# A cross-attention and expert kernel: output projection and router behind the first expert tile, and other engines for the splits of queries, keys and weights

## The chip, the cores and the metric

The kernel runs on one core of a Trainium2 chip. The metric is the device time of the execution in microseconds (us), lower is better. The engines of the core are named as the profile names them: PE (TensorE, matrix products; PEld are its weight loads), DVE (VectorE), ACT (ScalarE), POOL (GpSimd) and SP (SyncE, which here only issues transfers). Each engine works through its own list of instructions in order; semaphores make one wait for another.

## The reference

Eight batches of 256 tokens with 128 features go through cross-attention (16 heads of 8 features) and a layer of eight experts. Everything is float32.

```python
x = x + mha(layernorm(x), ctx, ctx)          # softmax over 256 keys, 16 heads, then @ Wo + bo
n = layernorm(x)
probs = softmax(n @ Wr + br)                 # 8 experts, the two largest are kept
h = relu(einsum('bsh,ehd->bsed', n, W1) + b1)        # 256 hidden features per expert
y = einsum('bsed,edh->bseh', h, W2) + b2
x = x + einsum('bseh,bse->bsh', y, cw)       # cw: the two kept probabilities, else 0
```

## The kernel before

**Precision by splitting.** Products of float32 accuracy are made of several products of a faster format (fp32r). A matrix is split into a high part (a copy rounded to fp32r) and a low part (the whole minus the high part). Expert products take three passes: high by high, high by low, low by high. Queries and keys are split too and their parts are stacked on partitions by transfers (`stack`, six of 128 KB a batch), so that one product of 32 rows holds all terms. Row 3 of each such stack of queries is the negated row maximum, so that the product already has the maximum subtracted; the transfers of it are called shifts (`shift`, two of 16 KB a batch, one for each half of the heads).

**Beats.** The work is a pipeline over the eight batches. A beat `t` does four heads of one batch; a batch enters every four beats. The tables at the top of the file give each stage of batch n the beat 4n plus an offset: row maxima at 0 to 3 (`maxima`: PE makes scores in a rotating set of three banks `turn_bank`, DVE reduces them to `negm`), shifts at 2 and 4, scores and exponentials at 3 to 6 (PE to `s_bank`, ACT `exponentials` to `probs`), values at 4 to 7 (PE to `o_bank`), heads at 7, output projection with residual (wo) at 8, second normalisation and transposes at 9 and 10, router at 10, transposed router weights at 11, the hidden tiles of the experts at 12 to 15 (four of sixteen tiles a beat) and the down tiles one beat later. Batches count from 0. Batches 4 to 7 (`later`) get their queries and keys projected at offset -8 and split and stacked at -7; batches 1 to 3 (`early`) do this in beats 0 to 2 already.

**Order in a beat.** Each engine has one function with a loop over beats and the order is written out by hand. PE in a beat: first pair of scores and maxima, values, transposes, second pair of scores and maxima, output projection or router where the beat has one, then four times (hidden tile, down tile), then transposes and projections of a later batch. A hidden tile goes through PE (`hidden`, L1324, three products), DVE (`gate`, L1009: bias, relu and router weight in one), ACT (`first_part`, L772: the high part) and POOL (`second_part`, L677: the low part) back to PE (`down`, L1337). The hidden tiles and the maxima share the three `turn_bank` buffers, so PE waits for DVE to have read a bank two or three uses back. DVE does maxima first, then residual or router work, then the four gates. ACT does its second exponentials first, then the four high parts, then normalisations, then the next beat's exponentials.

**Around the change.** ACT takes queries and keys from the bank with the bias (`q_whole`, `k_whole`, one buffer each), makes the high parts (L886, L887), and POOL makes the low parts (L689). ACT splits both expert weights into high parts, two pieces a beat in beats 5 to 8 (L788), POOL follows with the low parts in beats 6 to 9 (L623). POOL also spreads the bias of the experts to `b1_cols` (L613), which PE needs for four sums (`bias_sum`, L1301) in beats 3 to 6. The shifts of batches 0 and 1 are issued by ACT (L780), the others by SP (L541). `keep_busy` are products on PE whose result nobody uses. At the end (`ending`, `ENDING` is beat 35) the last batch has its own places between tiles.

## Time and profile before

| | |
|---|---|
| time of three runs | 262.13, 262.22 and 264.1 us, median 262.22 us |
| the profiled execution | 265.23 us, its span 263.4 us |
| PE busy (weight loads) | 232.6 us (180.6 us) |
| DVE, ACT, POOL busy | 190.8, 179.8, 158.3 us |
| mean granted clock of PE | 0.966 of full |

The span runs from the first to the last recorded instruction, the time has 1.8 us around it. A PE that is busy 88% of the span is not one at its peak, since its instructions overlap and their ends are modelled. The profile shows three stages: set-up and attention alone up to 75.7 us, the full pipeline of attention and experts up to about 227 us, and the last two batches' experts.

### The profile page before, as it was taken

The numbers are of one execution on the slowest core, as the hardware profiler recorded it, in microseconds if no ns is written. First come the engines' busy times: TensorE is split into PE (matmuls) and PEld (weight loads), VectorE is DVE, ScalarE is ACT, GpSimd is POOL, SyncE is SP. The second block draws the span as 40 slices with busy tenths as digits, with TensorE's granted clock in tenths as the row PEclk, the third lists the DMA queues.
The fourth block names the chain that finished last, engine by engine and source line by source line (L and its number), as shares of the span: only waits on it lengthen the run. The fifth ranks groups of instructions, "written<-read, shape, count | busy, mean of one in ns | idle before, by whom it ended". The sixth has DMA issues, their size and how long they took to land.

```text
span 263.4 us, 6250 instructions
## 1 busy us (share of the span) xinstructions
PE 232.6 (88%) x2192; PEld 180.6 (69%) x2192; DVE 190.8 (72%) x482; ACT 179.8 (68%) x453; POOL 158.3 (60%) x335
## 2 busy tenths in 40 slices
PE   6785887885989899989999999999999989988993
PEld 6663354553557687767777876777677767987992
DVE  7567566865667778777867887778787655886983
ACT  4377369886648786888587857786778677574651
POOL 6677514598317884688457946684658426365351
PEclk9999599998589999999999999999999999999999
DMA  5476513104150314130513040005002200200200
GB/s 173 146 222 230 166 45 117 30 2 135 35 177 2 123 41 167 42 122 5 162 33 131 6 162 22 2 7 161 20 6 53 114 20 4 81 0 25 80 22 20
DMA packets 15679, 20.49 MB, mean 78 GB/s; under 512 B 2640, under 2 KB 12832, under 8 KB 15520
## 3 DMA queue, kind: packets, MB, share of 16 engines
q1 hardware_dynamic: 14704, 19.63, 23.2%
q10 hardware_dynamic: 944, 0.46, 0.6%
q8 instruction: 18, 0.29, 0.5%
q14 instruction: 13, 0.11, 0.2%
HBM read 11.89 MB, written 1.11 MB: 49 GB/s over the span
## 4 chain that ended last, share of the span: by engine, by line
PE 57%; ACT 17%; DVE 9%; POOL 6%; issue 5%; DMA 2%; SPq 1%; ACTq 1%; POOLq 0%
PE turn_bank L1324 15%; PE y_bank L1337 12%; PE o_bank L1358 9%; PE s_bank L1383 7%; PE misc L1193 6%; ACT probs L796 5%; ACT g_hi L772 3%; DVE negm L996 2%; ACT x2n L766 2%; PE o_bank L1337 2%; DMA Qs<-shift_rows 1%; SPq L471 1%; PE misc L1280 1%; DVE g_t L1009 1%; ACT shift_rows L776 1%
## 5 line engine op out<-in xcount | busy, mean ns | idle before, releaser
L996 DVE TENSOR_REDUCE negm<-turn_bank 128x2 f32<-128x512 f32 x128 | 82.5, 687 | 42.3 <-PE turn_bank L1389 42.1
L677 POOL TENSOR_TENSOR g_lo<-g_t,g_hi 128x256 fp32r<-128x256 f32 x104 | 74.4, 739 | 21.0 <-ACT g_hi L772 20.8
L796 ACT ACTIVATE probs<-s_bank 128x512 f32<-128x512 f32 x128 | 68.5, 586 | 16.1 <-PE s_bank L1383 15.0
L772 ACT ACTIVATE g_hi<-g_t 128x256 fp32r<-128x256 f32 x128 | 51.3, 416 | 35.7 <-DVE g_t L1009 34.9
L1009 DVE SCALAR_TENSOR_TENSOR g_t<-turn_bank,b_neg,cw_b 128x256 f32<-128x256 f32 x128 | 56.4, 477 | 10.3 <-PE turn_bank L1324 9.4
L1383 PE MATMUL s_bank<-Qs,Ks 32*128 32x256 f32 x256 | 35.5, 342 | 11.2 <-ACT probs L796 8.8
L1324 PE MATMUL turn_bank<-x2T_hi,w_hi 128*128 128x256 f32 x128 | 40.6, 317 | 1.0 <-DVE g_t L1009 0.9
L1383 PEld LDWEIGHTS s_bank<-Qs,Ks 32*128 32x128 f32 x256 | 21.4, 193 | 25.3 <-ACT probs L796 15.3
L1358 PE MATMUL o_bank<-probs,v_pad 128*32 128x256 f32 x512 | 36.9, 408 | 0.0
L1324 PE MATMUL turn_bank<-x2T_hi,w_lo 128*128 128x256 f32 x128 | 35.8, 280 | 0.0
L1324 PE MATMUL turn_bank<-x2T_lo,w_hi 128*128 128x256 f32 x128 | 35.7, 279 | 0.0
L1389 PE MATMUL turn_bank<-Ks,Qs 32*128 32x256 f32 x256 | 34.0, 330 | 0.7 <-DVE negm L996 0.6
L1337 PE MATMUL y_bank<-g_hi,w_lo 128*128 128x256 f32 x112 | 31.7, 283 | 0.7 <-DVE g_lo L1071 0.7
L1337 PE MATMUL y_bank<-g_lo,w_hi 128*128 128x256 f32 x112 | 31.4, 280 | 0.0
L1337 PE MATMUL y_bank<-g_hi,w_hi 128*128 128x256 f32 x112 | 31.4, 280 | 0.0
L1324 PEld LDWEIGHTS turn_bank<-x2T_hi,w_hi 128*128 128x128 f32 x128 | 24.0, 188 | 4.4 <-DVE g_t L1009 1.6
L1324 PEld LDWEIGHTS turn_bank<-x2T_lo,w_hi 128*128 128x128 f32 x128 | 24.2, 189 | 0.0
L1324 PEld LDWEIGHTS turn_bank<-x2T_hi,w_lo 128*128 128x128 f32 x128 | 24.1, 188 | 0.0
L597 POOL TENSOR_TENSOR neg_mean<-mv,minus_one 128x2 f32<-128x2 f32 x16 | 3.1, 195 | 34.1 <-DVE mv L990 33.1
L1389 PEld LDWEIGHTS turn_bank<-Ks,Qs 32*128 32x128 f32 x256 | 21.5, 194 | 1.6 <-DVE negm L996 1.0
L1337 PEld LDWEIGHTS y_bank<-g_hi,w_lo 128*128 128x128 f32 x112 | 21.0, 188 | 1.0 <-DVE g_lo L1071 0.9
L1358 PEld LDWEIGHTS o_bank<-probs,v_pad 128*32 128x32 f32 x512 | 13.9, 113 | 11.0 <-issue 2.1
(171 smaller groups left out, 418.2 us busy)
## 6 DMA issues: line engine op xcount, KB each, us to landing
cw_b<-cw_scratch SPq DMA_DIRECT2D x6, 768.0 KB, 5.3
cw_b<-cw_scratch SPq DMA_DIRECT2D x10, 256.0 KB, 3.6
Ks<-k_hi SPq DMA_DIRECT2D x16, 128.0 KB, 2.1
Qs<-q_hi SPq DMA_DIRECT2D x14, 128.0 KB, 2.1
x_all<-in_x_dram SPq DMA_DIRECT2D x8, 128.0 KB, 3.1
Ks<-k_lo SPq DMA_DIRECT2D x8, 128.0 KB, 2.1
Qs<-q_lo SPq DMA_DIRECT2D x8, 128.0 KB, 2.1
cw_b<-in_L_ffn_W_dram SPq DMA_DIRECT2D x1, 1024.0 KB
```

Source lines behind the costliest of these rows:

```text
L677: pool.tensor_tensor(g_lo[:, n % G_BUFS, :], g_t[:, n % G_BUFS, :], g_hi[:, n % G_BUFS, :].bitcast(F32), ALU.subtract).then_inc(g_lo_ready ...
L766: act.activation(dst[:, t, :], x_all[:, NT * b.n + t:NT * b.n + t + 1, :], ACT.Identity, bias=nmr[:, ln, t:t + 1], scale=rstd[:, ln, t:t + ...
L772: act.activation(g_hi[:, n % G_BUFS, :], g_t[:, n % G_BUFS, :], ACT.Copy).then_inc(g_hi_ready, 1)
L796: act.activation(probs[:, h % P_BUFS, :, :], s_bank[h % 2][:, :, :], ACT.Exp, scale=EXP_SCALE).then_inc(p_ready, 1)
L996: dve.tensor_reduce(negm[:, b.par, :, maxima_head(b, h)], scores_bank(b, h), AX.X, ALU.max, negate=True).then_inc(negm_ready, 1)
L1009: dve.scalar_tensor_tensor(g_t[:, n % G_BUFS, :], hidden_bank(b, n), b1_neg[:, n:n + 1], cw_b[:, b.par, e, :], op0=ALU.max, op1=ALU.mult)\
L1193: return pe.transpose(dst, src, ident[0:src.shape[0], 0:src.shape[0]])
L1324: last = pe.matmul(hidden_bank(b, n), w[:, n, :], xT[:, b.par, :], start=k == 0, stop=k == 2)
L1337: last = pe.matmul(y_of(b), w[:, n, :], g[:, n % G_BUFS, :], start=n == 0 and k == 0, stop=n == TILES - 1 and k == 2)
L1358: last = pe.matmul(o_bank[cols, g, :], padded[:, head // 2, 16 * j:16 * j + 32], probs[:, n % P_BUFS, k, :], start=j == 0 and k == 0, stop ...
L1383: last_s = pe.matmul(s_bank[j][:, t, :], Ks[s.buf][rows, quad, t * P:(t + 1) * P], Qs[s.buf][rows, quad, :], start=True, stop=True)
L1389: last_m = pe.matmul(scores_bank(m, k + j)[:, t, :], Qs[m.buf][rows, quad, t * P:(t + 1) * P], Ks[m.buf][rows, quad, :], start=True, stop= ...
```

## The change

On PE, the output projection and the router stand behind the first hidden and down tile of their beat, not ahead of the four. DVE gates the first tile ahead of residual or router work, and in the loop of a beat a second one behind it; ACT makes the first high part ahead of the router's exponentials, and POOL the first low part ahead of the router weights. The value projection of batches 1 to 3 stands behind the second pair of scores.

Queries and keys of batches 1 to 3 are written whole to six free slots of `g_t` by ACT and split by POOL, high and low part. Those of batches 4 to 7 are written by ACT as high parts straight from the bank, and DVE makes the low parts from the bank. POOL makes both parts of the second expert weight; ACT keeps the high parts of the first, one piece a beat. The shifts of batches 0 and 1 are issued by SP, and the stacks of batches 2 and 3 are issued in beats 5 and 7. DVE splits the first queries ahead of normalising batch 1, and 4 of the 18 idle products in the set-up are gone.

```diff
-SPLITS, SPLIT_HI_FROM, SPLIT_LO_FROM = 4, 5, 6
+SPLITS, SPLIT_W1_FROM = 4, 6
+WEIGHT_PARTS = {4: (0,), 5: (1,), 6: (2,), 7: (3,), 8: (4, 5), 9: (6,), 10: (7,)}
-BUSY_IDENT, BUSY_LOADS, BUSY_STACK, BUSY_BEATS = 6, 4, 8, 2
+BUSY_IDENT, BUSY_LOADS, BUSY_STACK, BUSY_BEATS = 6, 2, 6, 2
...
# SP
-            stack(Batch(1))
-            stack(Batch(2))
+            stack(Batch(1), lambda: shift(Batch(0), 0))
             load_hidden()
             for t in beats:
                 if t == SCORES + 2:
                     sp.wait_ge(p_ready, HG + 1)
-                    stack(Batch(EARLY - 1))
+                    stack(Batch(2))
+                if t == SCORES + 4:
+                    stack(Batch(3))
...
# POOL
+            def split_weights(k):
...
+                if k < SPLITS:
+                    pool.tensor_copy(w_hi[:, rows, :], w_in[:, rows, :]).then_inc(w2_hi_ready, 1)
...
             def query_key_low(b):
-                pool.wait_ge(qk_hi_ready, 2 * b.n)
...
+                for whole, hi in zip(whole_of(b), (q_hi, k_hi)):
+                    pool.tensor_copy(hi[:, b.par, :], whole).then_inc(qk_early_hi, 1)
+                pool.wait_ge(qk_early_hi, 2 * b.n)
...
-                b = early(t, 1)
-                if b:
-                    query_key_low(b)
                 if t == 1:
                     pad_values(3)
+                if t == 2:
+                    spread_b1()
+                if t in range(EARLY - 2):
+                    query_key_low(Batch(t + 1))
+                if t == 0:
+                    pad_values(2)
+                if t == 3:
+                    query_key_low(Batch(EARLY - 1))
                     query_rows(3)
+                h, hq = experts(t, HIDDEN)
+                if h:
+                    second(h, QUAD * hq)
                 b = before_last(t, ROUTER)
                 if b:
                     combine_weights(b)
-                b = later(t, STACK)
-                if b:
-                    query_key_low(b)
...
# DVE
+            def query_key_low(b):
+                dve.wait_ge(qk_hi_ready, 2 * (b.n - EARLY + 1))
+                for n, (hi, lo) in enumerate(((q_hi, q_lo), (k_hi, k_lo))):
+                    dve.scalar_tensor_tensor(lo[:, b.par, :], qk_bank(b)[:, n * S:(n + 1) * S], bqk[:, n:n + 1],
+                                             hi[:, b.par, :].bitcast(F32), op0=ALU.add, op1=ALU.subtract)\
+                       .then_inc(qk_late_lo, 1)
...
-            first_normalise(Batch(1))
             dve.wait_ge(q0_hi_ready, 1)
             first_low(s_bank[1][:, 0, :], 0, q_hi, q_lo, q0_lo_ready)
+            first_normalise(Batch(1))
...
+                h, q = experts(t, HIDDEN)
+                if h:
+                    gate(h, QUAD * q)
                 b = before_last(t, CONTEXT)
                 if b:
                     residual(b)
...
+                if h:
+                    gate(h, QUAD * q + 1)
+                b = later(t, STACK)
+                if b:
+                    query_key_low(b)
...
# PE
-                b = before_last(t, CONTEXT)
-                if b:
-                    output_projection(b)
-                b = before_last(t, ROUTER)
-                if b:
-                    router(b)
...
                 for k in range(QUAD):
                     if h:
                         hidden(h, QUAD * hq + k)
                     if d:
                         down(d, QUAD * dq + k)
+                    if k == 0:
+                        b = before_last(t, CONTEXT)
+                        if b:
+                            output_projection(b)
+                        b = before_last(t, ROUTER)
+                        if b:
+                            router(b)
                     ending(t, k + 1)
```

The queue of SP in beats 0 to 5, before. (`cw_b` holds the expert weights while they are loaded, `c_cur` a context.)

```order
L471 DMA Qs<-q_hi 32x4x256 [waits qk_hi_ready,k_rows_ready,q_rows_ready]
L471 DMA Qs<-q_hi 32x4x256
L471 DMA Ks<-k_hi 32x4x256 x2
L471 DMA Qs<-q_lo 32x4x256 [waits qk_lo_ready]
L471 DMA Ks<-k_lo 32x4x256
L500 DMA cw_b<-in_L_ffn_W_dram 128x512 x4
L458 DMA c_cur<-in_ctx_dram 128x256 [waits inT_ps]
L471 DMA Qs<-q_hi 32x4x256 [waits k_rows_ready,qk_hi_ready,q_rows_ready,p_ready]
L471 DMA Qs<-q_hi 32x4x256
L471 DMA Ks<-k_hi 32x4x256 x2
```

And with the change:

```order
L477 DMA Qs<-q_hi 32x4x256
L477 DMA Ks<-k_hi 32x4x256 x2
L555 DMA Qs<-shift_rows 4x4x256 [waits shift0_ready]
L477 DMA Qs<-q_lo 32x4x256 [waits qk_lo_ready]
L477 DMA Ks<-k_lo 32x4x256
L506 DMA cw_b<-in_L_ffn_W_dram 128x512 x4
L464 DMA c_cur<-in_ctx_dram 128x256 [waits inT_ps]
L555 DMA Qs<-shift_rows 4x4x256 [waits shift1_ready]
L477 DMA Qs<-q_hi 32x4x256 [waits k_rows_ready,qk_early_hi,q_rows_ready,p_ready]
L477 DMA Qs<-q_hi 32x4x256
```

The transfer of the first shift is new and stands between the high and the low parts of batch 1; the four of the first expert weight and a context come ahead of the stack of batch 2, and the second shift of batch 0 stands behind them.

POOL in beats 1 to 3, before (`b_cols` is `b1_cols`):

```order
L689 TENSOR_TENSOR q_lo<-q_whole,q_hi 128x256 [waits qk_hi_ready]
L689 TENSOR_TENSOR k_lo<-k_whole,k_hi 128x256
L681 MEMSET v_pad 128x1024
L683 MEMSET v_pad 128x32 [waits v_zero]
L592 MEMSET Qs 128x1024
L689 TENSOR_TENSOR q_lo<-q_whole,q_hi 128x256 [waits qk_hi_ready]
L689 TENSOR_TENSOR k_lo<-k_whole,k_hi 128x256
L609 MEMSET b_cols 128x256
L613 COPY b_cols<-b_in 128x4 [waits b1_zero,w2_loaded]
L613 COPY b_cols<-b_in 128x4 x7
L638 CAST negm_parts<-negm 128x4x4 [waits negm_ready]
```

And with the change:

```order
L717 CAST q_hi<-g_t 128x256 [waits stacked0,qk_whole_ready]
L717 CAST k_hi<-g_t 128x256
L720 TENSOR_TENSOR q_lo<-g_t,q_hi 128x256 [waits qk_early_hi]
L720 TENSOR_TENSOR k_lo<-g_t,k_hi 128x256
L624 MEMSET b_cols 128x256
L628 COPY b_cols<-b_in 128x4 [waits b1_zero,w2_loaded]
L628 COPY b_cols<-b_in 128x4 x7
L659 CAST negm_parts<-negm 128x4x4 [waits negm_ready]
L661 TENSOR_TENSOR negm_parts<-negm,negm_parts 128x4x4 [waits parts1_hi]
L717 CAST q_hi<-g_t 128x256 [waits stacked1,qk_whole_ready]
L717 CAST k_hi<-g_t 128x256
L720 TENSOR_TENSOR q_lo<-g_t,q_hi 128x256 [waits qk_early_hi]
```

The bias is spread ahead of the split of batch 3, which has moved behind the second shift's split, and each split has two copies more.

DVE in a projection beat and the router beat behind it, before:

```order
L1009 SCALAR_TENSOR_TENSOR g_t<-turn_bank,b_neg,cw_b 128x256 [waits cw1_b_ready,z_ready] x4
L996 TENSOR_REDUCE negm<-turn_bank 128x2 [waits m_ready] x4
L1021 TENSOR_TENSOR logits<-misc,br_b 128x16 [waits router_ps]
L1024 MAX top<-logits 128x8 [waits logits_ready]
L1025 MAX top<-logits 128x8
L1029 TENSOR_TENSOR shifted<-logits,top 128x16 [waits top_ready]
L1031 MAX_INDEX top_i<-top,logits 128x8
L1032 MAX_INDEX top_i<-top,logits 128x8
L1038 CAST top_f<-top_i 128x16 [waits top_i_ready]
L1042 TENSOR_TENSOR chosen<-expert_no,top_f 128x16 [waits top_f_ready]
L1042 TENSOR_TENSOR chosen<-expert_no,top_f 128x16
```

And with the change:

```order
L1031 SCALAR_TENSOR_TENSOR g_t<-turn_bank,b_neg,cw_b 128x256 [waits cw1_b_ready,z_ready] x2
L1105 SCALAR_TENSOR_TENSOR q_lo<-misc,bqk,q_hi 128x256 [waits qk_hi_ready]
L1105 SCALAR_TENSOR_TENSOR k_lo<-misc,bqk,k_hi 128x256
L1031 SCALAR_TENSOR_TENSOR g_t<-turn_bank,b_neg,cw_b 128x256 [waits cw1_b_ready,z_ready] x2
L1018 TENSOR_REDUCE negm<-turn_bank 128x2 [waits m_ready] x4
L1031 SCALAR_TENSOR_TENSOR g_t<-turn_bank,b_neg,cw_b 128x256 [waits cw1_b_ready,z_ready]
L1043 TENSOR_TENSOR logits<-misc,br_b 128x16 [waits router_ps]
L1046 MAX top<-logits 128x8 [waits logits_ready]
L1047 MAX top<-logits 128x8
L1051 TENSOR_TENSOR shifted<-logits,top 128x16 [waits top_ready]
L1053 MAX_INDEX top_i<-top,logits 128x8
```

Two subtractions stand behind the second gate of the projection beat, and in the router beat one gate stands ahead of the router's operations.

## Rows read from the trace of the kernel before

**Rows 1.** Windows by stage: span, busy us of each engine (instructions), granted clock, DMA share, GB/s.

```profile
24.50:75.70 51.20, 41.21 (x407) 24.39 (x408) 32.57 (x75) 35.37 (x81) 27.48 (x66) 0.83 0.29 95
64.50:74.70 10.20, 9.64 (x74) 5.27 (x78) 5.51 (x16) 5.49 (x15) 3.19 (x11) 0.50 0.32 112
75.70:227.00 151.30, 142.75 (x1441) 112.88 (x1439) 114.97 (x301) 113.05 (x293) 97.29 (x197) 1.00 0.20 63
```

**Rows 2.** Waits, 75.7 to 227 us: who waited for whom, us in total, times, longest.

```profile
PE s_bank L1383 <- ACT probs L796: 3.1, 6, 0.9
PE misc L1280 <- ACT x2T_hi L822: 2.8, 6, 0.6
PE misc L1221 <- ACT shift_rows L776: 1.9, 6, 0.3
```

**Rows 3.** Timeline of 155 to 162 us: start, us, engine, instruction, idle before.

```profile
156.99 1.65 DVE L1009 SCALAR_TENSOR_TENSOR g_t<-turn_bank,b_neg,cw_b 128x256 f32<-128x256 f32 x4
...
160.04 1.06 ACT L796 ACTIVATE probs<-s_bank 128x512 f32<-128x512 f32 x2
...
161.15 0.19 PEld L1383 LDWEIGHTS s_bank<-Qs,Ks 32*128 32x128 f32 x2 [0.88 <-ACT probs L796]
```

**Rows 4.** Timeline, batches before beat 3: ACT, then weight loads of the beat.

```profile
23.48 0.47 ACT L878 ACTIVATE q_whole<-s_bank,bqk 128x256 f32<-128x256 f32 x1 [1.25 <-POOL k_lo L689]
...
24.52 0.18 PEld L1383 LDWEIGHTS s_bank<-Qs,Ks 32*128 32x128 f32 x1 [1.17 <-issue]
```

**Rows 5.** Chain that ended last, 24 to 36 us: start, us, what.

```profile
26.94 1.05 POOL b_cols L613 x8
...
28.03 1.89 PE y_bank L1301 x8
...
33.48 1.86 DMA Qs<-shift_rows
```

**Rows 6.** The same chain, 47 to 55 us.

```profile
49.31 2.78 POOL x_all L672 x4
52.09 2.47 POOL w_lo L623 x2
```

**Rows 7.** ACT and the DMA queue of SP, 38 to 66 us, timeline.

```profile
39.06 1.15 ACT L788 ACTIVATE w_hi<-cw_b 128x512 fp32r<-128x512 f32 x2
...
59.30 1.19 SPq L471 DMA_DIRECT2D Qs<-q_hi  x2
...
63.11 0.63 SPq L541 DMA_DIRECT2D Qs<-shift_rows  x1
...
65.06 0.28 PEld L1383 LDWEIGHTS s_bank<-Qs,Ks 32*128 32x128 f32 x1 [0.99 <-DMA Qs<-shift_rows]
```

**Rows 8.** Timeline at 78.01 us, first expert beat.

```profile
78.01 0.38 PE L1324 MATMUL turn_bank<-x2T_hi,w_hi 128*128 128x256 f32 x1 [0.88 <-DVE g_t L1009]
```

**Rows 9.** Timeline of 109 to 114 us: VectorE in a projection beat.

```profile
110.74 1.39 DVE L1009 SCALAR_TENSOR_TENSOR g_t<-turn_bank,b_neg,cw_b 128x256 f32<-128x256 f32 x3
112.35 0.49 DVE L1009 SCALAR_TENSOR_TENSOR g_t<-turn_bank,b_neg,cw_b 128x256 f32<-128x256 f32 x1 [0.23 <-PE turn_bank L1324]
```

**Rows 10.** A small VectorE operation at 64 and at 117 us, and POOL beside it.

```profile
63.90 0.78 DVE L1029 TENSOR_TENSOR shifted<-logits,top 128x16 f32<-128x16 f32 x1
...
63.92 0.73 POOL L629 TENSOR_TENSOR x2T_lo<-x2T,x2T_hi 128x256 fp32r<-128x256 f32 x1
...
117.34 0.17 DVE L1029 TENSOR_TENSOR shifted<-logits,top 128x16 f32<-128x16 f32 x1
```

**Rows 11.** GpSimd groups of the page: busy, mean ns, idle before.

```profile
L623 POOL TENSOR_TENSOR w_lo<-cw_b,w_hi 128x512 fp32r<-128x512 f32 x8 | 10.0, 1270 | 0.0
...
L689 POOL TENSOR_TENSOR q_lo<-q_whole,q_hi 128x256 fp32r<-128x256 f32 x7 | 5.1, 731 | 2.7 <-ACT k_hi L887 2.7
...
L638 POOL CAST negm_parts<-negm 128x16 fp32r<-128x16 f32 x16 | 3.7, 228 | 21.9 <-DVE negm L996 21.9
```

**Rows 12.** Weight loads in the ending, timeline.

```profile
233.10 0.20 PEld L1193 LDWEIGHTS misc<-ident,x2n 128*128 128x128 f32 x2 [0.69 <-issue]
```

116 lines of the change are left out of this document (62 added, 54 removed).

## The prediction

> **What bounds the kernel now.** I read the busy shares by stage first, then the waits, then the chain that ended last and the timeline at the places that the change touches. The windows [rows 1] show the first two of three stages, and a part of the first. From 24.5 to 75.7 us no engine is full (PE 41.2 of 51.2 us, and part of that at half clock); from 75.7 to 227 us PE is busy 142.8 of 151.3 us. The 8.5 us that PE lacks there have owners [rows 2]: 3.1 us for exponentials, 2.8 us ahead of the router, 1.9 us ahead of the output projection. The last two are what the new order on PE aims at.
>
> But a wait on PE is worth its length only if nothing else is as late. In beats 24 and 25 [rows 3] DVE does the four gates, behind the residual, from 156.99 to 158.64; ACT follows with high parts and normalisation, begins the exponentials at 160.04, and only then can PE go on, at 161.15, after 0.88 us of waiting. PE is there *ahead* of the chain DVE, ACT, exponentials. Saving 0.3 us earlier in the beat only makes that 0.88 longer.
>
> In the first stage the chain is one of small things in turn. Beat 3 starts at 24.52, where ACT had waited 1.25 us for POOL's low part, since there is one buffer of whole queries [rows 4]. Then POOL spreads the bias (26.94), and PE's first sum waits for it and takes 1.89 us; later a shift's transfer ends 1.86 us after 33.48 [rows 5]. From 49.31 to 54.56 the chain is POOL alone [rows 6]. At 59.30 SP begins six transfers of a stack, the shift stands behind them at 63.11, and PE resumes at 65.06 [rows 7].
>
> **The set-up: gains.** All times are shifts of the start of later beats.
>
> - Beats 0 to 2. The 1.25 us wait goes (six slots instead of one buffer), ACT does two copies less a batch, and the value projection no longer stands ahead of the second scores. Against it, the first queries' split ahead of batch 1's normalisation costs some 0.2 us. Behind the old wait there is already the first shift, now in SP's queue. Ends 0.8 and 2.5; I take 1.6, the wait and a little.
> - Beat 3. POOL spreads the bias ahead of batch 3's split. From the scores at 24.52 to the sum at 28.03 are 3.5 us, of which two sets of scores and the exponentials between them (1.06 us for a pair, [rows 3]) need about 2.1: 1.4 are waiting. The sum itself (1.89 us) then lies beside the second exponentials, for about 0.6 of it. Ends 1.0 and 2.6; I take 2.0.
> - Beat 4. The clock was 0.83 over the 51.2 us, so 17 us of it ran at half; 10.2 us are the later stretch [rows 1], some 7 us fell elsewhere. The sum of eight products at 28.03, long for its size, and beat 4 behind it are the likely place. A denser PE may keep the clock for part of it: about half of 1.89 us. Ends 0 and 0.9; I take 0.6.
> - Beats 5 to 7. ACT loses the high parts of the second expert weight (two pieces 1.15 us, [rows 7], ahead of the exponentials of beat 6) and half of the first weight's in each beat, and the issuing of shifts. Ends 1.15 (one pair) and 2.9 (all on the path); I take 1.5.
> - POOL from 49.31: four bias additions, 2.78 us, and 2.47 us for two low parts. In place of the two stand one copy and one low part.
> - Beat 10. High parts come straight from the bank, one pass of ACT less (about 0.8 us), so SP starts its six transfers earlier, and with them the shift: 0.9. Ends 0.3 and 1.5.
> - Beat 12. PE waits 0.88 us for the first gate, which stands behind the residual [rows 8]. With the gate in front this goes, though the value projection then waits for the second gate: 0.6, ends 0 and 0.9.
>
> The price of POOL's copies is in no row. The nearest are its 16-column cast at 0.228 us and the subtraction of 256 columns at 0.731 us [rows 11], so a 256-column copy lies between them, a 512-column one between 0.228 and 1.27 us. I take 0.5 and 0.75. Six and four of them are 6.0 us more for POOL, and batches 4 to 7 take 8 subtractions of 0.73 off it. POOL waited 21.9 us for maxima over the whole span [rows 11], so the early copies lie beside such waits; if they cost the upper end, that cover is gone (second rival). At my value the piece from 52.09 takes 2.0 instead of 2.47 us, and with the slightly later split ahead of it I count 0.2.
>
> The Trainium skill (GPSIMD Engine Reference, Engine selection) says that work with one input runs roughly at the engine's line rate and work with two inputs about half as fast. No run here shows a wide copy; by that page it would be near half of the subtraction, and the sum hardly moves.
>
> Sum of gains: 1.6 + 2.0 + 0.6 + 1.5 + 0.2 + 0.9 + 0.6 = 7.4 us. Ends: about 3 and 12.
>
> **The full pipeline: losses.** Output projection and router: 12 waits, 4.7 us in all [rows 2]; by the reading of rows 3 they are worth 0. Ends 0 and 4.7.
>
> Low parts on DVE. In a projection beat the four gates take 1.39 and 0.49 us with gaps for PE between [rows 9], 2.1 us from 110.74 to 112.84, where four in a row take 1.65 [rows 3]: 0.45 us are free. Two subtractions of the gate's form cost 0.47 each, 0.95 together; 0.5 us are left over. They stand ahead of the third gate; behind it wait PE's next scores (the banks), ACT's high parts, normalisation and exponentials, the chain that is already level with PE. Three such beats (13, 17, 21): 1.5 us. The fourth, beat 9, has no gates and is ruled by POOL. Ends 0 and 2.9.
>
> Router beats. One gate stands in front, so ACT and POOL get a tile while DVE does its small operations. The one with both inputs in SBUF took 0.78 us at 63.90 beside a POOL subtraction of 0.73 us, and 0.17 us alone [rows 10]. The new order puts a POOL subtraction beside `chosen` in each router beat from 14 to 34, six times. Ends 0 and 0.61 each. POOL begins about when `shifted` is done, and about half overlaps: 0.3 each, 1.8 us.
>
> The Trainium skill (SBUF — State Buffer, Who interferes with whom) speaks against this order: a DVE instruction with two SBUF inputs and a GpSimd one that reads SBUF exclude each other for a whole instruction. The trace at 64 us agrees (0.78 against 0.17 us). By the rule the full 0.61 us could be lost each time, 1.9 us more than my sum.
>
> The ending. Heads and residual of the last batch now stand behind two gates, not one: about 0.5 us each (0.49, [rows 9]). PE waited 0.69 us for the normalised last batch already [rows 12], so there is no slack for it: 1.0 us. Ends 0 and 2.
>
> Sum of losses: 1.5 + 1.8 + 1.0 = 4.3 us. Net gain 3.1 us. The profiled execution took 265.23 us (its span 263.4), 3.0 us above the median of 262.22; against its own time the sum gives 262.1, against the median **259.1 us**.
>
> **The rivals.**
>
> *More is gained (256.0 us, chance 0.22).* From 64.5 to 74.7 us PE had a granted clock of 0.50 and was busy 9.64 of 10.2 us [rows 1]. It fell after a stretch of waits, the last one 0.99 us for the shift [rows 7]. If those waits shrink and the stretch goes, up to 4.8 us of products are saved; exponentials and maxima need some of it, so 3. For it: the change shortens exactly those waits. Against it: the beats before stay thin on PE.
>
> *The start's gain is given back (262.2 us, 0.19).* POOL's ten copies cost 0.73 and 1.27 us: 9.5 us, 3.5 more than I counted. From beat 4 POOL has no pause before 52.09, so nearly all of it arrives at the second normalisation and the maxima's split of beat 9. 3.1 less 3.1 is no change. Against: a copy has one input. The same time comes out if the second shift of batch 0 lands late behind 1 MB of expert weight in SP's queue.
>
> *Slower: DVE becomes the ring's bound (266 us, 0.14).* Place: beats 13 to 34, between second maxima and last gate. Price: 3 x 0.95 for the low parts, 6 x 0.61 beside POOL, 2 in the ending: 8.6 us, against 3 to 7 us of gain in the start: up to 5 slower, 4 taken. It decides from about 1.2 us a batch on in six batches. For: DVE's chain is the late one in rows 3. Against: DVE is busy only 115 of 151.3 us [rows 1], and PE paces the gates of other beats.
>
> **The numbers.** Forecast 0.45, its own range 256.5 to 261.5. 1% is 2.6 us and about what a measurement of this kernel can tell from no change. Below 259.6 lie 0.27 of the forecast's 0.45, 0.22 of the first rival and 0.03 of the second: 0.52 faster. Within 1% (to 264.8): 0.18, 0.15, and 0.02 of the last: 0.35. Slower: 0.13. The range goes from 253.5 (first rival with more from the start) to 264.0, leaving out most of the last rival and a little below.
>
> **What will show it.** The span to beat 13's first scores should be 7 us shorter, with no `q_whole` wait, the sum of beat 3 starting before 27 us and the shift ahead of beat 11 issued 8 us earlier. PE's waits at router and projection should be gone and its wait for exponentials longer by about as much. `chosen` should be longer in router beats. The forecast is wrong if POOL's copies are near 0.73 us, if the low clock goes, or if the stage of the full pipeline gets shorter.

## The result: 0.8% faster, where 1.2% was forecast

The changed kernel takes 261.86 us in the median of 20 executions (259.28 to 267.23), the kernel before 263.18 us in 20 (261.88 to 265.59). The ratio is 0.9923, with an interval of 0.9895 to 0.9951: 2.0 us faster by the ratio, 1.3 us by the medians. I had forecast 3.1 us. (The ratios leave out executions that are more than 1.5% above the fastest of their kernel; the medians and the ranges have them all.) The profiled execution of the changed kernel took 261.77 us (span 260.0, mean granted clock 0.986), almost its median; that of before, 265.23 us, was 2 us above its own. So the pair of traces shows a difference of 3.4 us, of which a part is the one execution of before.

The start of the scores of each beat, taken from PE's first product for the row maxima (from beat 32 on, from its first product into `s_bank`), gives the place. This is worked out from the traces (us per stretch; "first" is the start of beat 0, and "34-end" ends with the last instruction):

```
kernel             first   0-2     3     4   5-7   8-9    10    11    12    13 14-15 16-17  13-33  34-end
before             12.95 11.61  5.30  5.75 12.52  9.73  7.21  5.86  9.17  5.57 13.40 13.53 135.33  47.96
changed            13.38 10.27  3.37  4.38 12.14  9.57  6.47  5.66  8.14  6.40 13.63 13.52 136.86  49.74
```

Up to beat 13 the changed kernel gains 6.7 us, loses 1.5 in beats 13 to 33, and 1.8 behind. In these two kernels the last two columns are at full clock but for the very end. Over all traces below they repeat to 0.1 us for the same code there, but for e1 and e12, whose half clock reaches up to beat 13. The stretches up to beat 12 depend on where half clock falls and on when one transfer lands, which are findings below.

PE's waits from 69 to 222 us of the changed kernel (who waited for whom: us in total, times, longest):

```profile
PE s_bank L1421 <- DVE g_t L1031: 4.6, 10, 0.8
PE s_bank L1421 <- ACT probs L821: 4.5, 8, 1.0
PE misc L1231 <- POOL cw L684: 1.0, 1, 1.0
PE turn_bank L1362 <- DVE g_t L1031: 1.0, 1, 1.0
```

Against [rows 2] (whose 1.9 us at the projection counts six waits from 75 us on; from 75.7 us they are five and 1.7 us): the waits ahead of router and projection (4.7 us) are gone, that for exponentials grew from 3.1 to 4.5, and 4.6 us of waiting for gates and 1.0 for the combined weights are new. The wait of the first expert beat [rows 8] is still 1.0 us. The groups that answer to [rows 10] and [rows 11], in the page and the groups by shape (busy, mean ns of one, idle before):

```profile
L1060 DVE CAST top_f<-top_i 128x16 f32<-128x16 uint32 x8 | 2.6, 325 | 0.3
L1064 DVE TENSOR_TENSOR chosen<-expert_no,top_f 128x16 f32<-128x16 f32 x16 | 2.1, 173 | 0.3
L640 POOL CAST w_hi<-cw_b 128x512 fp32r<-128x512 f32 x4 | 2.4, 608 | 0.0
L717 POOL CAST k_hi<-g_t 128x256 fp32r<-128x256 f32 x3 | 1.2, 403 | 0.0
```

GpSimd's copies cost 0.40 and 0.61 us (I took 0.5 and 0.75). `chosen` is as long as before (0.173 against 0.176 us); it is the conversion ahead of it, `top_f`, that grew. Here is the same group before:

```profile
L1038 DVE CAST top_f<-top_i 128x16 f32<-128x16 uint32 x8 | 1.4, 176 | 0.3
```

### The profile page after: what moved, and what is told of

Its sections match the earlier page's. It is cut to its first block, busy times and chain, and to the rows that moved or that the text cites. A ratio compares the mean times of both kernels' runs of the same rounds, so it can differ in the third digit from the quotient of the medians.

```text
span 260.0 us, 6220 instructions
## 1 busy us (share of the span) xinstructions
PE 228.4 (88%) x2184; PEld 178.3 (69%) x2184; DVE 194.7 (75%) x490; ACT 174.4 (67%) x435; POOL 157.9 (61%) x337
## 4 chain that ended last, share of the span: by engine, by line
PE 51%; DVE 18%; ACT 13%; issue 7%; POOL 6%; DMA 3%; POOLq 0%; DVEq 0%; ACTq 0%; SPq 0%
PE turn_bank L1362 11%; PE s_bank L1421 8%; PE y_bank L1375 8%; PE o_bank L1396 7%; DVE negm L1018 5%; ACT probs L821 5%; PE misc L1231 5%; DVE g_t L1031 4%; ACT g_hi L803 3%; PE turn_bank L1427 2%; PE o_bank L1375 2%; ACT x2n L797 2%; PE y_bank L1347 1%; POOL w_lo L644 1%; DMA cw_b<-cw_scratch 1%
## 5 line engine op out<-in xcount | busy, mean ns | idle before, releaser
L1018 DVE TENSOR_REDUCE negm<-turn_bank 128x2 f32<-128x512 f32 x128 | 82.5, 687 | 32.8 <-PE turn_bank L1427 32.6
L803 ACT ACTIVATE g_hi<-g_t 128x256 fp32r<-128x256 f32 x128 | 52.2, 418 | 43.2 <-DVE g_t L1031 41.9
L821 ACT ACTIVATE probs<-s_bank 128x512 f32<-128x512 f32 x128 | 68.5, 586 | 13.9 <-PE s_bank L1421 13.4
L1421 PE MATMUL s_bank<-Qs,Ks 32*128 32x256 f32 x256 | 34.5, 332 | 16.0 <-ACT probs L821 8.3
L1362 PE MATMUL turn_bank<-x2T_hi,w_hi 128*128 128x256 f32 x128 | 41.3, 323 | 1.0 <-DVE g_t L1031 1.0
L1396 PE MATMUL o_bank<-probs,v_pad 128*32 128x256 f32 x512 | 35.1, 393 | 0.0
L1427 PE MATMUL turn_bank<-Ks,Qs 32*128 32x256 f32 x256 | 33.1, 321 | 0.0
L1375 PE MATMUL y_bank<-g_hi,w_hi 128*128 128x256 f32 x112 | 31.4, 280 | 0.0
L1375 PE MATMUL y_bank<-g_lo,w_hi 128*128 128x256 f32 x112 | 31.4, 280 | 0.0
L1427 PEld LDWEIGHTS turn_bank<-Ks,Qs 32*128 32x128 f32 x256 | 20.9, 187 | 1.5 <-DVE negm L1018 1.0
L1375 PEld LDWEIGHTS y_bank<-g_hi,w_hi 128*128 128x128 f32 x112 | 21.1, 188 | 0.0
```

The lines of the kernel that those rows point to most:

```text
L803: act.activation(g_hi[:, n % G_BUFS, :], g_t[:, n % G_BUFS, :], ACT.Copy).then_inc(g_hi_ready, 1)
L821: act.activation(probs[:, h % P_BUFS, :, :], s_bank[h % 2][:, :, :], ACT.Exp, scale=EXP_SCALE).then_inc(p_ready, 1)
L1018: dve.tensor_reduce(negm[:, b.par, :, maxima_head(b, h)], scores_bank(b, h), AX.X, ALU.max, negate=True).then_inc(negm_ready, 1)
L1362: last = pe.matmul(hidden_bank(b, n), w[:, n, :], xT[:, b.par, :], start=k == 0, stop=k == 2)
L1375: last = pe.matmul(y_of(b), w[:, n, :], g[:, n % G_BUFS, :], start=n == 0 and k == 0, stop=n == TILES - 1 and k == 2)
L1396: last = pe.matmul(o_bank[cols, g, :], padded[:, head // 2, 16 * j:16 * j + 32], probs[:, n % P_BUFS, k, :], start=j == 0 and k == 0, stop ...
```

## The experiments

Three parts can be told apart: the **set-up**; the **split** of later queries and keys straight out of the bank, with low parts on DVE; and the **order** of the pipeline and the ending. I first took them apart, then halved the order, then put together what paid. Each median is given beside one of the kernel before that was measured with it. A kernel is named by the first part of its label (e2 is `e2_order_back`). "Ratio" is against the kernel before, with its 95% interval. The beats of all traces, as above:

```
kernel             first   0-2     3     4   5-7   8-9    10    11    12    13 14-15 16-17  13-33  34-end
e4_setup_only      12.39 10.26  3.37  4.38 12.16  9.58  7.18  5.24  7.48  5.58 13.40 13.53 135.32  48.05
e2_order_back      14.81 10.26  3.37  5.74 11.88  9.56  6.42  4.95  7.48  5.90 13.40 13.86 136.26  47.98
e3_low_pool        12.34 10.27  3.38  4.38 12.15  9.57  7.18  5.10  8.70  6.06 13.63 13.19 135.83  49.76
e1_ending          12.49 10.26  3.37  4.39 12.14  9.57  6.43  4.84  9.43  9.01 13.52 13.51 139.32  48.65
e5_order_only      12.81 11.63  5.41  5.61 12.51  9.71  7.22  5.55  6.86  6.08 13.61 13.19 135.80  49.73
e6_wo_late         12.34 10.26  3.37  4.43 12.63  9.58  6.42  4.43  7.27  6.40 13.39 13.52 135.78  47.92
e9_router_late     12.36 10.27  3.37  4.45 12.13  9.58  6.45  5.60  7.83  5.90 13.62 13.87 137.33  48.67
e7_low_last        14.80 10.27  3.37  5.83 12.15  9.57  6.42  4.87  7.48  5.56 13.41 13.54 135.28  47.96
e8_best            15.15 11.37  4.23  5.76 11.89  9.57  6.43  4.44  7.24  6.07 13.41 13.19 134.85  47.99
e15_best_again     12.70 10.27  3.37  4.44 12.14  9.58  6.46  4.52  7.40  6.07 13.44 13.19 134.83  47.98
e12_w2_act         12.69 10.26  3.37  4.39 12.03  9.62  6.44  5.66  9.80  5.66 13.39 13.18 134.39  47.91
e11_bias_late      15.11 11.42  7.35  5.75 12.14  9.57  6.42  4.46  6.86  6.08 13.41 13.19 134.79  47.97
e13_beats_busy     12.44 10.27  3.38  4.55 12.14 12.16  6.13  4.70  6.87  6.06 13.39 13.19 134.81  47.98
e10_more_busy      12.89 10.26  3.37  4.42 12.59  9.57  6.42  4.46  6.96  6.05 13.40 13.19 134.79  48.01
e14_start_busy     12.32 10.27  3.37  5.71 12.14  9.57  6.43  4.88  7.87  6.07 13.44 13.19 134.83  47.97
e16_both_busy      12.64 10.44  3.38  4.37 11.89 10.61  6.14  4.70  6.86  6.07 13.40 13.18 134.84  47.98
```

In e1 the clock is at half from 71.4 to 81.6 us, and that is its beat 13 of 9.01 us; in e12 from 71.0 to 74.4.

### The parts: set-up alone, order alone, order back

Set-up alone is the changed kernel with its order and its split undone. Its edit, in the part of ACT that takes later batches' queries and keys (the low parts go back to GpSimd behind the combination of weights, the order as in the kernel before):

```diff
-                for n, hi in enumerate((q_hi, k_hi)):
-                    dst, done = (hi[:, b.par, :], qk_hi_ready) if b.n >= EARLY else (whole_of(b)[n], qk_whole_ready)
+                for n, whole in enumerate((q_whole, k_whole)):
+                    dst, done = (whole[:, :], qk_late_whole) if b.n >= EARLY else (whole_of(b)[n], qk_whole_ready)
+                if b.n >= EARLY:
+                    for whole, hi in ((q_whole, q_hi), (k_whole, k_hi)):
+                        act.activation(hi[:, b.par, :], whole[:, :], ACT.Copy).then_inc(qk_hi_ready, 1)
```

> Only the set-up of the change: early queries and keys split by GpSimd out of gate slots, shift rows sent by SyncE, the second expert weight's high parts on GpSimd, the bias spread earlier, fewer dummy products. Later batches' split (whole, high on ACT, low on GpSimd) and the order of pipeline and ending as before. Theory (the start's gain is real and the rest of the change pays back): the trace gives 6.7 us up to beat 13, of which about 2 us are the profiled execution of the kernel before being above its median; 4.7 us less than the kernel before. Rival (the one trace of before was an unlucky one, and the start gained little): 1 to 2 us less than before, about as much as the whole change.

Measured: 257.48 us against 263.01 of before (5.5 less; ratio 0.9813, 0.9768 to 0.9859, which is 4.9). Beats 13 to 33 take 135.32 us, to 0.01 what they took before, and the ending 48.05. That is as the theory has it: the set-up gains, and the rest of the change gives back.

Order alone, the kernel before with the order's edits and nothing else:

> The kernel before with only the new order of the full pipeline and the ending. Set-up and splitting of queries and keys as before. Theory (the order is a net loss, 1.3 us in the ending and 0.7 us in beat 34): 2 us more than the kernel before. Rival (the order is a gain of 1 to 2 us in the pipeline, which the low parts on DVE took back in the changed kernel): the same or up to 1 us less than the kernel before.

Measured: 265.05 against 263.01 (ratio 1.0091, 1.0054 to 1.0128). The order is a loss of 2.0 to 2.4 us: 0.5 in beats 13 to 33, 1.8 in the ending.

Order back, the changed kernel without the order:

> The changed kernel with the order of the full pipeline and of the ending as before (output projection and router ahead of the expert tiles on PE; residual, router selection and router exponentials ahead of gates and high parts; weights' combination ahead of the low parts on GpSimd). The set-up of the change and the splitting of later queries and keys out of the bank stay. Theory (the new order is a net loss): it cost 1.3 us at the last batch's heads and residual and 0.7 us in beat 34, where PE waits 1.0 us for the combined weights, and it gains nothing in between, since PE's waits only moved to the exponentials: 2.0 us less than the changed kernel. Rival (the order gained in the pipeline what PE's waits at router and projection were worth, 0.3 to 0.4 us in each of 12 beats as beats 12, 16 and 20 show): 1 to 2 us more than the changed kernel.

Measured: 259.09 against 263.01, ratio 0.9800 (0.9750 to 0.9850). It is 2.8 us under the changed kernel's own median, and by the ratios 3.2, where 2.0 was expected; the traces put 0.6 on beats 13 to 33 and 1.8 on the ending. The rival falls. The rest is within the intervals, the places of half clock and the late transfer of beat 12.

The split alone was undone in a fourth:

> The changed kernel with the later batches (4 to 7) split as before: two whole copies and two high parts on ACT, two low parts on GpSimd, through the one buffer of whole queries and keys. The new order and the set-up stay. Theory (the split out of the bank is worth nothing in sum): beat 10 takes 7.2 us in place of 6.45 (ACT), beats 13, 17 and 21 0.32 us less each (DVE): within 0.3 us of the changed kernel. Rival (my prediction: 0.9 us gained in beat 10, 1.5 us lost on DVE): 0.6 us less than the changed kernel; or, if ACT is the bound of the projection beats with two more passes in them, 1 us more.

Measured: 260.50 against 263.47, ratio 0.9894 (0.9858 to 0.9930): 0.8 us less than the changed kernel by the ratios, with overlapping intervals. The traces are sharper: beat 10 takes 7.18 in place of 6.47 us, and beats 13 to 33 135.83 in place of 136.86. The split gains 0.7 us once and loses 1.0 later, 0.3 in sum, as the theory has it; the medians lean to the rival, my prediction's own sum. The two are too near to each other for this run.

### The order, halved

Projection late, router as before. On PE:

```diff
-                b = before_last(t, CONTEXT)
-                if b:
-                    output_projection(b)
...
+                    if k == 0:
+                        b = before_last(t, CONTEXT)
+                        if b:
+                            output_projection(b)
```

> The set-up and the split out of the bank as in the change, the pipeline's order as before, but for one thing: the output projection of a batch behind the first expert tile on PE, with the first gate ahead of the residual on DVE (beats 12, 16, 20, ... 32). Router, high parts and GpSimd's order as before, the ending as before. Theory (the order has a good half and a bad half, and this is the good one): beats 16+17 and 20+21 took 0.35 us less together with the new order, 24 and 28 0.05, 32+33 0.25: 1.0 us less than the variant with the whole order back (which stood 3.9 us below the kernel before), 4.9 us below before. Rival (what my prediction said: a wait on PE at the projection is worth nothing, since the exponentials are as late): the same as that variant, 3.9 us below before.

Measured: 256.59 against 263.47, ratio 0.9725 (0.9681 to 0.9769). That is 6.9 us less than before, where 4.9 was expected, and 2.0 (by the ratios) to 2.5 less than with the whole order back; the beats below account for 0.7 of these, and no run shows where the rest comes from. PE's waits in its trace from 66 to 220 us:

```profile
PE s_bank L1416 <- ACT probs L818: 3.7, 6, 1.0
PE misc L1313 <- ACT x2T_hi L844: 2.8, 6, 0.6
PE s_bank L1416 <- DVE g_t L1025: 1.4, 5, 0.3
```

and in that of the variant with the whole order back, from 67 to 220 us:

```profile
PE s_bank L1412 <- ACT probs L818: 3.1, 6, 0.9
PE misc L1309 <- ACT x2T_hi L844: 2.8, 6, 0.6
PE misc L1250 <- ACT shift_rows L804: 2.0, 6, 0.3
PE turn_bank L1353 <- DVE g_t L1025: 0.9, 1, 0.9
PE s_bank L1412 <- DVE g_t L1025: 0.8, 3, 0.3
```

The six waits of 2.0 us at the projection are gone, and 1.2 of them came back at the scores; the wait for the first gate fell from 0.9 to 0.2. By the beats the move gains 0.34 us in 16 and 17 and again in 20 and 21, 0.24 in 32 and 33, and 0.04 in 24 and 25 and in 28 and 29. In beats 12 and 13 it gains 0.21 and loses 0.50.

The loss in beat 13 stands in every pair that differs by this move (6.08 in e5 against 5.57 before, 6.07 in e8 against 5.56 in e7). The gain in beat 12 is larger where the transfer of the spread weights is not late (see the clock and the late transfer below): 6.86 us in e5, e11 and e16, against 7.48 in e2, e4 and e7, is 0.6.

Router late, projection as before (on PE, DVE, ACT and GpSimd; here GpSimd):

```diff
+                if h:
+                    second(h, QUAD * hq)
                 b = before_last(t, ROUTER)
                 if b:
                     combine_weights(b)
```

> As the variant with the whole order back, but with the router behind the first expert tile on PE, the first gate ahead of the selection on DVE, the first high part ahead of the router's exponentials on ACT and the first low part ahead of the combination on GpSimd (beats 14, 18, ... 34). Output projection and ending as before. Theory (the bad half): each router beat and the one behind it take 0.20 us more together (beats 14 to 31, five times), and beat 34 takes 0.67 us more, as PE waits for the combined weights: 1.7 us more than the variant with the whole order back. Rival (the router's later place is neutral, the loss came from the ending alone): within 0.3 us of that variant.

Measured: 260.71 against 263.47, ratio 0.9887 (0.9839 to 0.9934): 1.6 us more than with the order back by the medians, 2.3 by the ratios, where 1.7 was expected. In the traces it is 1.07 in beats 13 to 33, 0.2 for each router beat with the one behind it, and 0.7 from beat 34 on.

The mechanism is in the timeline of a router beat. The changed kernel, 85 to 87.1 us (start, us, engine, instruction, idle before):

```profile
85.05 0.74 POOL L698 TENSOR_TENSOR g_lo<-g_t,g_hi 128x256 fp32r<-128x256 f32 x1 [1.25 <-ACT g_hi L803]
...
85.40 0.42 DVE L1060 CAST top_f<-top_i 128x16 f32<-128x16 uint32 x1
...
85.85 0.26 DVE L1064 TENSOR_TENSOR chosen<-expert_no,top_f 128x16 f32<-128x16 f32 x2
...
86.03 1.26 DVE L1031 SCALAR_TENSOR_TENSOR g_t<-turn_bank,b_neg,cw_b 128x256 f32<-128x256 f32 x3
...
87.05 0.35 PE L1421 MATMUL s_bank<-Qs,Ks 32*128 32x256 f32 x1 [0.37 <-DVE g_t L1031]
```

and with the order back, where GpSimd has nothing to do at that point:

```profile
85.61 0.18 DVE L1054 CAST top_f<-top_i 128x16 f32<-128x16 uint32 x1
85.83 0.26 DVE L1058 TENSOR_TENSOR chosen<-expert_no,top_f 128x16 f32<-128x16 f32 x2
...
86.00 1.67 DVE L1025 SCALAR_TENSOR_TENSOR g_t<-turn_bank,b_neg,cw_b 128x256 f32<-128x256 f32 x4
...
87.88 0.38 PE L1412 MATMUL s_bank<-Qs,Ks 32*128 32x256 f32 x1
```

With the new order PE is through 0.2 us sooner, but DVE's gates end at 87.29, behind the start of the scores; with the old one they end at 87.67, ahead of it (87.88). Against the start of beat 15 the exponentials behind ACT's high parts then start at 1.08 us and not at 0.63, and PE's second scores at 2.21 and not at 1.76 (the maxima on DVE at 0.58 and 0.59, no later): PE saves 0.24 us in beat 14 and gives back 0.46 in beat 15. Of DVE's lateness 0.24 us is the conversion, which ends (85.82) just as GpSimd's subtraction does (85.79). It belongs to the router's half: the median of the eight conversions is 0.41 us in the changed kernel and in e9, and 0.18 in e2 and e6. No run takes it away by itself. The Trainium skill (SBUF — State Buffer, Who interferes with whom) lists the casts among the DVE instructions that can take the ports shared with GpSimd, if their operands meet its conditions, and says that the one that starts second then waits for the whole other one. The trace agrees: 0.42 against 0.18 us. I had put that rule on `chosen`, with its two inputs, and `chosen` did not meet a subtraction here.

From beat 34 the price is another one. GpSimd in the changed kernel does a low part before the combination; the router's results come later as well, and PE waits for the weights:

```profile
218.06 0.38 PE L1231 MATMUL misc<-ident,cw 128*16 128x128 f32 x2 [1.05 <-POOL cw L684]
```

The same wait in the variant with the router alone late (the router half owns it):

```profile
217.21 0.38 PE L1232 MATMUL misc<-ident,cw 128*16 128x128 f32 x2 [1.05 <-POOL cw L684]
```

### The ending and the low parts

The ending with heads and residual behind one gate:

```diff
-                if h:
+                if h and t < ENDING:
                     gate(h, QUAD * q + 1)
...
-                        if n > QUAD * q + 1:
+                        if n > QUAD * q + (t < ENDING):
                             gate(h, n)
```

> The changed kernel with one thing put back: in the ending (beats 35 on) the last batch's head normalisation and its residual stand behind one gate on DVE again, not behind two. Theory (the ending pays): in the two traces the lead of the changed kernel falls from 4.52 us to 4.00 at the heads' transposes and from 4.00 to 3.25 at the residual; put back, that returns, 1.3 us less than the changed kernel. Rival (the ending is not where the time goes, because a gate moved from behind to ahead only shifts the wait to the expert products): no change, within 0.3 us of the changed kernel.

Measured: 260.52 against 263.01, ratio 0.9873 (0.9829 to 0.9916): 1.3 us less than the changed kernel by both ways of comparison, though the intervals overlap. From beat 34 to the end the traces have 48.65 against 49.74 us. The rows that it takes away are DVE's of the changed kernel, the last batch's heads behind a gate that itself waited for PE, and so the residual:

```profile
220.61 0.48 DVE L1031 SCALAR_TENSOR_TENSOR g_t<-turn_bank,b_neg,cw_b 128x256 f32<-128x256 f32 x1 [0.67 <-PE turn_bank L1362]
221.01 0.35 DVE L1071 RECIPROCAL rden<-misc 128x32 f32<-128x32 f32 x1
...
225.49 0.48 DVE L1031 SCALAR_TENSOR_TENSOR g_t<-turn_bank,b_neg,cw_b 128x256 f32<-128x256 f32 x1 [0.68 <-PE turn_bank L1362]
225.89 0.41 DVE L1080 TENSOR_TENSOR x_all<-misc,x_all 128x256 f32<-128x256 f32 x1
```

I had priced each at one gate, 0.5 us. But the second gate also waits for its own expert product (0.67 and 0.68 us).

The low parts behind the fourth gate:

```diff
-                        if b and n == QUAD * q + 1:
+                        if b and n == QUAD * q + 3:
                             query_key_low(b)
```

> The variant with the whole order back, and the low parts of queries and keys on DVE (beats 13, 17, 21) behind the fourth gate in place of the second. Theory: each of the three beats lost 0.32 us there (6.02 against 5.70), since two gates stand behind the low parts and the next scores and exponentials behind those; behind the fourth gate they delay only the next maxima, for which there are three banks: 0.9 us less than the variant with the order back. Rival (DVE's low parts cost the same wherever they stand, or the stacks' transfers become late): no change, or up to 0.5 us more.

Measured: 258.89 against 263.47, ratio 0.9787 (0.9732 to 0.9842); that is no clear difference from 0.9800, as its executions differ by 5 us among themselves. The beats settle it: 13 takes 5.56 in place of 5.90, 16 and 17 13.54 in place of 13.86, and 13 to 33 135.28 in place of 136.26, the whole 0.98 us. At this place the low parts on DVE cost nothing against the kernel before (135.33).

### Both good halves, and what the set-up's terms are worth

> Both good halves together: the change's set-up and split out of the bank, the output projection behind the first expert tile with the first gate ahead of the residual, the low parts on DVE behind the fourth gate; router, its exponentials, the combination and the ending in the order of before. Theory (the two are independent): 0.33 us less in each of beats 13, 17 and 21 than the variant with the projection alone behind the tile (256.6 us against 263.5 of before, 6.9 less): 255.6 us at the same clock, 7.8 below the kernel before. Rival (with the gate ahead of the residual, the DVE chain of the projection beats is no longer late, and the place of the low parts is worth nothing): 6.9 below before.

Measured: 257.18 against 263.37, ratio 0.9756 (0.9704 to 0.9809). By the medians that is 6.2 us below before, neither the theory's 7.8 nor less than the projection alone (256.59). The beats have the 0.9 us (13 to 33: 134.85 against 135.78), which is the theory's sum and against the rival, and the traced execution's start fell badly, see below. Once more, unchanged:

> The variant with both good halves once more, unchanged, as the one against which the dummies are read: 256.5 to 257.5 us, with a spread of some 5 us between executions, by the places of the half-clock stretches.

Measured: 255.76 against 263.54, ratio 0.9713 (0.9677 to 0.9750), 0.7 us under the expected range, with a spread of 7.1 us (255.06 to 262.20). Beats 13 to 33 take 134.85 and 134.83 us, 0.5 below the kernel before and 2.0 below the changed one, and the ending is that of before. The second run shows it faster than before by more than 2% and clearly faster than the changed kernel. It beats both.

Two terms of the set-up were then undone on it. The bias spread behind the split of batch 3 again (in GpSimd's beat 2):

```diff
-                if t == 2:
-                    spread_b1()
-                if t in range(EARLY - 2):
+                if t in range(EARLY - 1):
                     query_key_low(Batch(t + 1))
+                if t == 2:
+                    spread_b1()
```

> The variant with both good halves, and the spreading of the expert bias on GpSimd in beat 2 behind the split of batch 3's queries and keys again, as in the kernel before. Theory (my prediction's term for beat 3, which the traces show at 1.93 us, 5.30 against 3.37): PE's first sum waits again and beat 3 takes 4.5 to 5.3 us: 1.5 to 1.9 us more than the variant. Rival (the bias was on the path only because the split was late through the one buffer of whole queries; with that gone it has slack): 0 to 0.5 us more.

Measured: 260.35 against 263.37, ratio 0.9897 (0.9863 to 0.9930): 3.2 us more by the medians, 3.7 by the ratios with e8. Theory and rival both had less (1.5 to 1.9, 0 to 0.5). The beats put 3.1 us on beat 3 (7.35 against 4.23 in e8, both with half clock there). Why more is in GpSimd's and PE's timeline:

```profile
27.94 0.40 POOL L717 CAST q_hi<-g_t 128x256 fp32r<-128x256 f32 x1 [1.14 <-DMA Ks<-k_lo]
...
30.55 1.45 POOL L628 COPY b_cols<-b_in 128x4 f32<-128x4 f32 x8
```

```profile
32.05 1.89 PE L1333 MATMUL y_bank<-cw_b,b_cols 128*16 128x128 f32 x8 [3.05 <-POOL b_cols L628]
```

The new split of batch 3 has a wait of its own (1.14 us, for the transfers that free batch 1's parts) and copies that the old one did not have. Behind them the bias is spread at 30.55 us, where the kernel before did it at 26.94 [rows 5]. So the change to the split and the move of the bias belong together; the gain of the move by itself can't be read from this run.

The second weight's high parts on ACT:

```diff
-                    pool.tensor_copy(w_hi[:, rows, :], w_in[:, rows, :]).then_inc(w2_hi_ready, 1)
...
+                act.activation(w2_hi[:, rows, :], w2_in[:, rows, :], ACT.Copy).then_inc(w2_hi_ready, 1)
```

> The variant with both good halves, with the high parts of the second expert weight (beats 4 to 7, one piece each) on ACT instead of GpSimd. Theory (the ACT relief is small, because ACT had pauses there: beats 5 to 7 took 0.36 us less in the changed kernel and 0.04 of it in beat 6): 0.3 to 0.6 us more than the variant. Rival (my prediction: two pieces, 1.15 us, stood ahead of the exponentials of beat 6 and more behind): 1.5 us more.

Measured: 258.18 against 263.37, ratio 0.9767 (0.9716 to 0.9818), no difference from e8's 0.9756. Beats 5 to 7 take 12.03 us, inside the 11.88 to 12.16 of the variants without half clock there, against 12.52 before. Here my prediction was far off, and PE's waits say why. Before, 35.6 to 48.2 us:

```profile
PE s_bank L1383 <- ACT probs L796: 2.5, 5, 0.9
PE s_bank L1383 <- DMA Qs<-shift_rows: 0.6, 1, 0.6
```

changed, 31.4 to 43.6 us:

```profile
PE s_bank L1421 <- DMA Qs<-shift_rows: 1.9, 2, 1.0
PE s_bank L1421 <- ACT probs L821: 0.7, 3, 0.3
PE s_bank L1421 <- DVE negm L1018: 0.5, 1, 0.5
```

3.1 us of waiting before, 3.1 after. ACT's share fell by 1.8 us, and the shift's transfer and the maxima took its place. In e12 the same three are 1.2, 1.1 and 0.6 us: the second weight's high parts bring 0.4 of ACT's 1.8 back. The rest of ACT's relief (the first weight's one piece a beat, the shifts that it no longer issues) was not undone by itself.

Is it the move of the shifts to SP that made them late? In part, and it is not what holds the stretch. The first wait (0.9 us, beat 5) is for a transfer issued at 29.29 us, as soon as ACT had its rows (29.26). The rows of the second (1.0 us, beat 7) were ready at 37.24, but SP had the stack of batch 2 in front of them and issued at 37.95. In e4 SP was free for it (rows at 36.24, issued at 36.27); there PE waits 1.2 us for the maxima in that place, and beats 5 to 7 take the same 12.16 us.

### The clock and a late transfer

The executions of the changed kernel lie 8 us apart, those of before 4. The traces show two things that differ between executions of the same instructions. The first is the clock. In e8 the full clock was first granted at 7.3 us and was lost again at 10.7, within a wait of PE of 2.0 us; in e6, with the same instructions there, it was granted at 5.3 us and kept to 32.6. e8:

```profile
11.57 0.66 PE L1226 MATMUL s_bank<-ident,xn 128*128 128x128 f32 x2 [2.01 <-DVE xn L1116]
...
12.46 2.77 PE L1342 MATMUL o_bank<-ident 128*128 128x128 f32 x12
15.15 0.79 PE L1422 MATMUL turn_bank<-Ks,Qs 32*128 32x256 f32 x4
```

e6:

```profile
10.44 0.41 PE L1226 MATMUL s_bank<-ident,xn 128*128 128x128 f32 x2 [1.74 <-DVE xn L1116]
...
10.91 1.50 PE L1342 MATMUL o_bank<-ident 128*128 128x128 f32 x12
12.34 0.50 PE L1422 MATMUL turn_bank<-Ks,Qs 32*128 32x256 f32 x4
```

Windows over the dummy products (span, busy us of PE, PEld, DVE, ACT, POOL, granted clock, DMA share, GB/s), e8 and then e6:

```profile
10.80:15.10 4.30, 3.53 (x16) 3.38 (x16) 1.61 (x9) 1.74 (x4) 2.69 (x9) 0.50 0.53 153
```

```profile
10.80:12.30 1.50, 1.50 (x15) 1.42 (x13) 0.63 (x4) 0.60 (x1) 1.36 (x5) 1.00 0.69 195
```

The scores start at 15.15 or 12.34 us; 1.3 of these 2.8 us are the dummy products at half clock. The half clock moves on through the set-up: beat 3 takes 4.23 or 3.37 us with and without it, beat 4 5.75 or 4.4, beat 11 5.66 or 4.43.

The second is a transfer. In beat 11 SP writes the first router weights to memory and, when they have landed, spreads them to `cw_b`, which the first gate of beat 12 needs. The changed kernel and e6:

```profile
63.47 0.31 SPq L538 DMA_DIRECT2D cw_scratch<-cwT  x1
66.53 0.80 SPq L547 DMA_DIRECT2D cw_b<-cw_scratch  x2
70.27 0.48 DVE L1031 SCALAR_TENSOR_TENSOR g_t<-turn_bank,b_neg,cw_b 128x256 f32<-128x256 f32 x1 [1.17 <-DMA cw_b<-cw_scratch]
```

```profile
62.49 0.31 SPq L538 DMA_DIRECT2D cw_scratch<-cwT  x1
63.88 0.80 SPq L547 DMA_DIRECT2D cw_b<-cw_scratch  x2
```

From the one to the other it takes 3.06 us in the changed kernel and 1.39 in e6; by the profile SP waits 2.7 and 1.0 us of that for the write to land. In twelve of the eighteen traces it is 1.4 to 1.5 us, in six (the changed kernel, e1, e3, e9, e12, e14) 2.0 to 3.5, and in those beat 12 takes 7.8 to 9.8 us (with half clock too in e1 and e12), against 6.9 to 7.5 in the others whose beat 12 is at full clock. The clock at that place is full in the changed kernel (half only from 58.1 to 65.0 us). What makes the write land late no run shows.

Four kernels try to keep the half clock away with more dummy products (`keep_busy`); e14 and e16 have six more behind the first value projection.

```diff
-BUSY_IDENT, BUSY_LOADS, BUSY_STACK, BUSY_BEATS = 6, 2, 6, 2
+BUSY_IDENT, BUSY_LOADS, BUSY_STACK, BUSY_BEATS = 6, 4, 8, 2      # e10
+BUSY_IDENT, BUSY_LOADS, BUSY_STACK, BUSY_BEATS = 6, 2, 6, 6      # e13, e16
                 value_projection(Batch(0))
+                keep_busy(y_bank[:, S:S + P], 6)      # e14, e16
```

> The variant with both good halves, and PE's dummy products at the start as in the kernel before (four in place of two behind the first transposes, eight in place of six before the first scores). Theory (the changed kernel's wide spread is the place of its half-clock stretches): in the traces with a half-clock stretch from 11.0 to 14.4 us the first scores start at 14.8 us, in those without one at 12.3 to 13.4, 2.4 us later; with more dummy products that stretch does not appear, and no execution should begin its scores later than 13.5; the median within 0.3 us, the slower executions 1 to 2 us closer to the median. Rival (the fewer dummy products are a gain of their own, since they stand ahead of real products): 0.3 to 0.5 us more, with the same spread.

Measured: 257.86 us (255.53 to 260.48), ratio 0.9821 (0.9762 to 0.9881). No gain, and the spread is 5 us as with fewer. Neither theory nor rival is shown: its one trace has no low stretch at the start, and the median stands 0.7 us above e8's and 2.1 above e15's, inside their spreads.

> The variant with both good halves, and six dummy products of PE in place of two in each of beats 8 to 11, where PE waits for GpSimd and the maxima. It tests the first rival of my prediction, the half-clock stretch behind 57 us (beat 11 took 5.2 to 5.7 us with it and 4.43 without, beat 12 7.5 to 9.8 and 7.24). Theory (PE's waits in beats 8 to 10 bring the low clock on, and its worth is 1 to 3 us where it falls): the stretch between 57 and 75 us is gone from the trace and the median is 1 us below the same kernel without the dummies. Rival (the stretches are set off by the start, or the dummies stand in PE's way): the same median or 0.5 to 1 us more, as 16 more dummies of 0.125 us a half are 2 us of PE work, part of it on the path.

Measured: 256.85 us (255.22 to 259.23) against 263.54, ratio 0.9746 (0.9709 to 0.9784), 1.1 us more than e15. Its trace has no half clock between 57 and 75 us (it has one from 43.3 to 46.7), and beats 11 and 12 take 4.70 and 6.87 us; but beats 8 and 9 take 12.16 in place of 9.57. A part of these 2.6 us is the half clock, which in this trace stands in beat 8: in e16, with the same dummies there and no half clock, they take 10.61. So the dummies cost 1.0 us there, and beats 10 to 12 give 0.7 back (17.70 us in e16 against 18.38 in e15).

> The variant with both good halves, and six more dummy products of PE behind the first value projection, where PE waits 1.7 us for batch 1's normalisation (8.70 to 10.44 us in the trace without a low stretch at the start). Theory (this wait lets the clock fall from 10.7 us on in some executions, and the twelve halves of dummy products that follow then take 2.76 us in place of 1.50): no start of the scores behind 13.5 us, the slowest of six executions within 2.5 us of the fastest, the median 1 to 1.5 us less. Rival (the low clock at the start is not brought on by this wait): the spread stays at 5 us and the median is the same.

Measured: 256.65 us (255.62 to 259.51), ratio 0.9753 (0.9708 to 0.9798). In this kernel and the next the added products overwrite batch 0's values in their bank, so these two compute something else than the reference and stand here for their times alone; the other instructions are the same. The median did not fall, which is the rival's forecast; the six lie within 3.9 us, e15's within 7.1, where the theory had 2.5.

> The variant with both good halves, with both sets of dummy products (start and beats 8 to 11). Theory: no half-clock stretch but at the very end, 255.0 us with a spread under 2 us. Rival (the clock falls elsewhere, or the dummies are in the way): 257 to 258 us.

Measured: 256.55 us (255.66 to 258.53), ratio 0.9769 (0.9731 to 0.9807). Its trace has no half clock before 252.6 us and a mean clock of 0.998, and the six executions lie within 2.9 us. The spread is narrower, though not under the theory's 2 us, but the fastest execution is 0.6 us slower than e15's and the median no better than e15's, and 1.6 above the theory's 255.0. With six executions each this is an indication. The start is the same code in thirteen traces, and four of them (e2, e7, e8, e11) have the low stretch there and begin the scores at 14.8 to 15.2 us, the other nine at 12.3 to 13.4; of the three with more dummies at the start (e10, e14, e16) none has it. That is too few to tell.

## Why the prediction was wrong

The direction was right, and so were most of its mechanisms. The size was not: of three sums, the set-up's gain was 2.9 us too large at equal clock, the pipeline's loss too large by 1.8 and the ending's too small by 0.8. The steps that failed are the terms of beats 3 and 4, priced from a stretch at half clock (2.6 us taken, 1.1 measured), the term of beats 5 to 7, where ACT's relief was taken as the gain (1.5 taken, 0.4 measured), and the ending (1.0 taken, 1.8 measured).

**Beats 0 to 2**, 1.6: measured 1.34 (11.61 against 10.27). The wait for the whole queries [rows 4] is gone.

**Beat 3**, 2.0: the pair of traces shows 1.93, and the first sum starts at 25.77 us, ahead of the 27 I had asked for. But [rows 5] had the sum at 1.89 us because it ran at half clock (the granted clock is 0.50 from 26.9 to 33.8 us there); the changed kernel's row is

```profile
25.77 1.05 PE L1339 MATMUL y_bank<-cw_b,b_cols 128*16 128x128 f32 x8
```

and the same beat at half clock (e8) takes 4.23. At equal clock the term is 1.07, not 2.0. What it is at full clock on both sides no trace shows, since both traces with the old set-up have half clock there (5.30, and 5.41 in e5).

**Beat 4**, 0.6: 1.37 in the pair (5.75 against 4.38), nothing at equal clock (5.74 in e2, 5.76 in e8). These two terms are where a profile taken at an unlucky clock made the gain look larger than it is at equal clock. Of the sixteen traces with the new set-up eleven have full clock through both beats, and neither of the two with the old one has; but the mean granted clock of the executions rises by 0.01 only, so most of what is not lost here is lost elsewhere.

**Beats 5 to 7**, 1.5: 0.4. This is the single term that failed most. I priced ACT's relief by ACT's work, and named nothing as late next. It was the shift's transfer and the maxima: PE's waits there are 3.1 us as before, and the two pieces of the second weight that I priced at 1.15 us are worth nothing measurable (12.03 us with them on ACT again, e12, against 12.14).

**GpSimd from 49.31**, 0.2: beats 8 and 9 gained 0.16. **Beat 10**, 0.9: 0.74, and all of it from the high parts straight from the bank (e3 and e4, which lack them, have 7.18). SP's transfer of the shift,

```profile
57.65 0.57 SPq L555 DMA_DIRECT2D Qs<-shift_rows  x1
```

starts 5.5 us earlier than in [rows 7], not 8, as less was gained ahead of it.

**Beat 12**, 0.6: right where the transfer is on time, and hidden in the pair. In the changed kernel's trace the wait for the first gate [rows 8] is there as before, 1.0 us, since the gate itself, in front of its queue now, had waited 1.17 us for the late transfer of the spread weights; the 1.0 us by which the beat is shorter (8.14 against 9.17) comes with 3.8 us of half clock in the kernel before's. The kernels with the transfer on time and full clock show 7.48 with the old order and 6.86 with the new: 0.6. But beat 13 then takes 0.5 more, which I had not looked at; it is in the loss of the pipeline below.

These terms, with 0.2 of beat 11 at half clock (5.66 against 5.86), sum to 4.5 us at equal clock, where I had 7.4. That the pair of traces shows 6.7, near the forecast, is luck: 0.9 and 1.4 of beats 3 and 4 are the kernel before's half clock there, as is 0.4 of beat 12 after the late transfer is taken off, and 0.4 goes the other way in the start of beat 0 (13.38 against 12.95).

**Projection and router**, "worth 0": half right. The router's waits were worth less than nothing. The projection's were worth 0.3 us each where I had not looked. I read one stretch, beats 24 and 25 [rows 3], where the exponentials are as late, and there the move indeed gives 0.04; beats 16, 20 and 32 gave 0.34, 0.34 and 0.24, and beat 13 took 0.5 of it back.

**Low parts on DVE**, 1.5: 1.0, 0.33 a beat and not 0.5. **Router beats**, 1.8: 1.0 to beat 31, in the right place and by the right chain, on another instruction than I named. These two, less the projection's 0.5 in beats 13 to 33, make 1.5 of loss there, where I had 3.3. The prediction's other sign, a longer `chosen`, did not come.

**The ending**, 1.0: 1.8. Heads and residual were 1.1 of it (e1). The other 0.7 is the wait for the combined weights in beat 34; I had counted beat 34 as one of six router beats at 0.3 each, and did not ask who waits for GpSimd's combination where no exponentials are there to hide it.

Sum at equal clock and with the transfer on time: 4.5 less 1.5 less 1.8 is 1.2 us. Measured are 1.3 to 2.0. What is left, up to 0.8, can be clock: the median of the mean granted clock is 0.984 over 20 executions of the changed kernel and 0.974 to 0.977 in the four sets of the kernel before, and each 0.01 is at most 2.6 us. So the first rival, more gained by less half clock, may have been true in part, at a fraction of its price. That share is a bound and not shown by itself. The pipeline's loss that was taken too large made up for a part of the gains that were, so the forecast stood nearer than its terms. The other two rivals fell: GpSimd's copies were cheaper than I took them, and the set-up's gain was not given back (e4), but paid out in the full pipeline and the ending. The third (266 us) had the right places of loss, but 3.3 us there and not 8.6 (its own terms, 2.9, 3.7 and 2, add up to 8.5).

## What to carry to other kernels

When a wait is taken from an engine, read every beat in which it stands, not one. The same 0.3 us of PE at the projection was worth 0.34 in one beat and 0.04 in another, and at the router less than nothing, as the engines that feed the next beat were moved later by it. An order that pays where the engine is fed by one neighbour should be tried part by part: here one half gained 0.7 us in its traces, the other lost 1.8, and with the ending and the low parts they hid more than half of a gain of 5 us. When work is taken from an engine, name what is late next: here PE waited as long as before, for something else.

A row from a stretch at half clock shows up to twice the usual duration on PE (1.89 against 1.05 us for the same sum). Price terms from rows at the clock that an average execution has, or say both.

## What the hardware showed

GpSimd's copy with conversion takes 0.40 us for 256 columns and 0.61 for 512, where its subtraction takes 0.73 and 1.27. The Trainium skill (GPSIMD Engine Reference, Engine selection) calls GpSimd's work with one input roughly line-rate and its work with two inputs about twice as slow as VectorE's. The rows agree in so far as one input takes 0.55 and 0.48 of two; but the same subtraction of 256 columns (`g_lo`) takes 0.74 us on GpSimd and 0.55 on VectorE in the changed kernel, 1.35 times and not twice.

A DVE conversion of 16 columns grew from 0.18 to 0.42 us beside a GpSimd subtraction. Kernels with the same instructions up to there start their scores at 12.3 or at 15.2 us; in e8 the clock fell to half within a wait of PE of 2.0 us, in e6, with a wait of 1.7 us in the same place, it did not. A small write to memory let the next transfer go after 1.4 us in twelve traces and after 2.0 to 3.5 in six. Beats at full clock repeat to some 0.05 us each. A comparison of beats settled in one trace what 6 to 20 timed executions could not.
